# Causal mask of the diagonal blocks in the row-maximum pass: added by VectorE while it reduces, instead of by a TensorE product

## What was changed

On diagonal blocks TensorE no longer multiplies identity by mask into the bank; VectorE reads the scores from PSUM and the mask from SBUF, adds them, writes the sum in bf16 to a new 1 KB tile, `masked`, that nothing reads, and takes the row maximum of the sum in the same operation. Other blocks are reduced as before. The added last line has the instruction of the new operation encoded when the program is built.

```diff
@@ layout
+    v["masked"] = m("masked", 16 * KB, 1 * KB)
@@ pe_maxima
-    bank = v["p"][f"s1_{n % 2}"][:]
-    if g == t:
-        pe.matmul(bank, v["idn16"], v["amask"], start=True, stop=False)
-    pe.matmul(bank, v["Q"][:, h * 1024 + t * 128:h * 1024 + t * 128 + 128],
-              v["K"][h % 6][:, g * 512:(g + 1) * 512], start=(g < t), stop=True).then_inc(s["s1"], 1)
+    pe.matmul(v["p"][f"s1_{n % 2}"][:], v["Q"][:, h * 1024 + t * 128:h * 1024 + t * 128 + 128],
+              v["K"][h % 6][:, g * 512:(g + 1) * 512], start=True, stop=True).then_inc(s["s1"], 1)
@@ dve_maxima
-    dve.reduce_max(pm[:, t * 8 + g:t * 8 + g + 1], v["p"][f"s1_{n % 2}"][:], axis=AX).then_inc(s["mx"], 1)
+    top = pm[:, t * 8 + g:t * 8 + g + 1]
+    if g == t:
+        dve.tensor_tensor_reduce(v["masked"], v["p"][f"s1_{n % 2}"][:], v["amask"], 1.0, -3.0e38,
+                                 op0=ALU.add, op1=ALU.max, accum_out=top).then_inc(s["mx"], 1)
+    else:
+        dve.reduce_max(top, v["p"][f"s1_{n % 2}"][:], axis=AX).then_inc(s["mx"], 1)
@@ build
+    mybir.codegen_inst_isa_subclasses(nc)
```

## The computation

```python
q = rmsnorm(x @ wq_a.T) @ wq_b.T                   # 32 heads of 128, half of it with rotary positions
ckv, k_pe = split(x @ wkv_a.T)                     # 256 latent + 64 rotary
k_nope, v = split(rmsnorm(ckv) @ wkv_b.T)          # 32 heads of 64 and 128
scores = einsum('bqhd,bkhd->bhqk', q_full, k_full) * softmax_scale
scores = where(causal, scores, finfo.min)          # S = 4096
attn = softmax(scores, axis=-1)
x = layernorm(x + einsum('bhqk,bkhd->bqhd', attn, v).reshape(B, S, 4096) @ wo.T)
x = layernorm(x + gated_low_rank_ffn(x))           # 64 experts of rank 8, top 16
```

## Where the time went without the edit

| | |
|---|---|
| time, median of 3 runs | 2467.56 us (2465.27 to 2468.69) |
| profiled execution: span of the slowest core | 2464.3 us (cores 2453.3 to 2464.3) |
| granted TensorE clock, mean of the span | 0.970 to 0.972 |
| TensorE matmul busy, whole span | 2233.0 us (91%) |
| VectorE busy, whole span | 1273.4 us (52%) |
| ScalarE busy, whole span | 1158.2 us (47%) |
| chain that ended last | PE 84%, DVE 6%, issue 4%, DMA 3%, ACT 2% |
| stretch 1000 to 1500 us (attention): TensorE, VectorE, ScalarE busy | 473.23, 378.25, 359.88 of 500 us, clock 1.00 |
| mask products in the chain (line 552) | 2% of the span |
| score products of the first pass in the chain (line 553) | 7% |

### One profiled run, no edit

The page is one execution under the profiler, slowest core; times in us unless marked ns, Lnnn a source line. Parts: engine busy times, 40 slices in busy tenths (PEclk is TensorE's granted clock), DMA queues, the critical chain, the costliest instruction groups (busy, mean ns, idle before and its releaser), DMA issues.

```text
span 2464.3 us, 58546 instructions; the slowest of 8 cores (2453.3 to 2464.3 us)
## 1 busy us (share of the span) xinstructions
PE 2233.0 (91%) x20136; PEld 1376.4 (56%) x20488; DVE 1273.4 (52%) x2584; ACT 1158.2 (47%) x2049; POOL 229.8 (9%) x928
## 2 busy tenths in 40 slices
PE   4599999969999999999999999999989999998785
PEld 2256653426666666666666666666644444444342
DVE  0011125577777777777777777777502111113465
ACT  0021225637777777777777777776600000005554
POOL 1000015420000000000000000000001110000000
PEclk8799999979999999999999999999999999998898
DMA  9998884010000000000000000000066665562023
GB/s 154 167 152 136 135 130 69 1 19 2 2 2 2 2 2 2 2 2 2 2 2 3 2 2 3 2 2 2 2 120 144 132 146 119 110 126 45 35 103 137
DMA packets 31525, 137.30 MB, mean 56 GB/s; under 512 B 3600, under 2 KB 7952, under 8 KB 21264
## 3 DMA queue, kind: packets, MB, share of 16 engines
q0 software_dynamic: 17168, 99.76, 24.4%
q1 hardware_dynamic: 14080, 33.78, 3.9%
HBM read 216.50 MB, written 16.78 MB: 95 GB/s over the span
## 4 chain that ended last, share of the span: by engine, by line
PE 84%; DVE 6%; issue 4%; DMA 3%; ACT 2%; another core or an unknown queue 1%; DVEq 0%; POOLq 0%; POOL 0%; ACTq 0%
PE psE L713 17%; PE s L586 11%; PE pv L605 10%; PE s L553 7%; PE s L569 5%; PE psK L474 5%; PE wk L519 5%; PE psO L488 5%; PE psC L654 5%; PE psY L781 3%; PE wk L510 2%; DVE pm L1092 2%; PE psZ L755 2%; PE s L552 2%; DMA x<-x_r 2%
## 5 line engine op out<-in xcount | busy, mean ns | idle before, releaser
L1092 DVE TENSOR_REDUCE pm<-s 128x1 f32<-128x512 f32 x1152 | 788.6, 688 | 222.6 <-PE s L553 213.0
L915 ACT ACTIVATE P<-s 128x512 bf16<-128x512 f32 x1152 | 613.1, 597 | 170.9 <-PE s L586 154.9
L605 PE MATMUL pv<-Vx,P 128*128 128x129 bf16 x4608 | 448.7, 220 | 8.6 <-POOL P L443 0.3
L713 PE MATMUL psE<-wo,Q 128*128 128x512 bf16 x2007 | 441.7, 380 | 7.5 <-DMA wo<-wo_r 4.4
L605 PEld LDWEIGHTS pv<-Vx,P 128*128 128x128 bf16 x4608 | 333.7, 97 | 109.9 <-issue 1.0
L586 PE MATMUL s<-Q,K 128*128 128x128 bf16 (+3 forms) x4608 | 374.0, 215 | 3.3
L553 PE MATMUL s<-K,Q 128*128 128x512 bf16 x933 | 357.5, 384 | 8.2 <-DVE pm L1092 6.1
L586 PEld LDWEIGHTS s<-Q,K 128*128 128x128 bf16 x4608 | 288.6, 97 | 121.2 <-issue 66.3
L713 PEld LDWEIGHTS psE<-wo,Q 128*128 128x128 bf16 x2048 | 200.6, 98 | 248.3 <-issue 8.2
L1043 DVE TENSOR_TENSOR x<-psE,xres 128x512 bf16<-128x512 f32 x64 | 44.3, 692 | 366.0 <-PE psE L713 365.9
L905 ACT CAST Vx<-wk 128x512 bf16<-128x512 f32 x256 | 150.1, 586 | 146.5 <-PE wk L519 145.1
(11 more groups left out here) (125 smaller groups left out, 2032.1 us busy)
## 6 DMA issues: line engine op xcount, KB each, us to landing
x<-x_r POOLq DMA_DIRECT2D x32, 1024.0 KB, 24.4
wo<-wo_r POOLq DMA_DIRECT2D x32, 1024.0 KB, 8.6
xres<-x_own SPq DMA_DIRECT2D x16, 1024.0 KB, 9.9
out<-x SPq DMA_DIRECT2D x32, 512.0 KB, 3.0
wqa<-wqa_r POOLq DMA_DIRECT2D x4, 2048.0 KB, 79.0
wqb<-wqb_r POOLq DMA_DIRECT2D x4, 2048.0 KB, 24.4
A<-A_r POOLq DMA_DIRECT2D x32, 128.0 KB, 9.0
B<-B_r POOLq DMA_DIRECT2D x4, 1024.0 KB, 17.6
```

The source lines that it names most:

```text
L605: mm = pe.matmul(out, v["P"][n % RING][:, b * 128:(b + 1) * 128], v["Vx"][h % 2][:, kb * VSTRIDE:kb * VSTRIDE + 129], start=(kb == 0), sto ...
L713: mm = pe.matmul(p[f"psE{t}"][:], v["Q"][:, h * 1024 + t * 128:h * 1024 + t * 128 + 128], v["wo"][k % 3][:, j * 512:(j + 1) * 512], start= ...
L915: act.activation(v["P"][n % RING], v["p"][f"s2_{n % 3}"][:], AF.Exp, scale=SOFTMAX_SCALE).then_inc(s["ex"], 1)
L1092: dve.reduce_max(pm[:, t * 8 + g:t * 8 + g + 1], v["p"][f"s1_{n % 2}"][:], axis=AX).then_inc(s["mx"], 1)
```

## Expected

The prediction took TensorE to bound the attention stage: 52 us from 248 mask products minus 4 us given back leaves 48 us, so 2467.6 - 48 = 2419.6; it predicted 2420 us, range 2408 to 2442.

## On the chip

The kernel now needs 1.8% less time.

The changed kernel takes 0.982 of the time of the kernel before, with an interval of 0.980 to 0.984: about 2422 us against 2466.14 us (five runs), so about 44 us less. The median of all five runs of the changed kernel is 2473.41 us, because in three of them the cores of one die had a lower granted clock (0.909 to 0.953, against 0.97); the ratio leaves those runs out, and the undisturbed ones are 2421.56 and 2422.37 us.

What follows compares the result with a forecast made beforehand.

Steps and rivals of the forecast that it cites:

- TensorE bounds the attention stage: Attention stage: TensorE's rows follow with few gaps and VectorE mostly waits for scores, so removing 256 mask products shortens the path.
- Each product is worth 0.21 us: Attention loop: mask products overlap, so each takes 0.21 us of TensorE's order, not 0.38; 248 give about 52 us.
- The eight products of head 0: Ahead of the loop: VectorE's reductions of 0.69 us set the pace there, so removing these mask products counts for nothing.
- The fused operation costs 0.7 to 0.8 us: VectorE, diagonal blocks: sum with maximum replaces the 688 ns reduction; estimated from a 692 ns addition of PSUM and SBUF tiles.
- The smaller slack: Maximum pass: the margin between VectorE's bank release and TensorE's next product shrinks, giving back some 4 us.
- The sum: Whole kernel: 52 us gained minus 4 given back leaves 48 us, from 2467.6 to 2419.6 us.
- The way to the other side: VectorE's fused operation takes say 3 us, holding both score banks, so TensorE waits: about 2475 us or more; slower 0.05.
- the operation of twice the length, 1.4 us: VectorE, diagonal blocks: a fused operation this long would be mostly absorbed by the slack and give about 2435 us.

## Review

### Why the prediction was right, and which term was too small

**TensorE bounds the attention stage, so a mask product taken away gives its place back.** This held. With the products removed and plain reductions in place of the fused operation (no mask in the first pass at all), the kernel took 2418.01 us against 2464.94 us. With the fused operation added and the products kept it took 2467.89 us, ratio 1.0011. The main cause of the result is therefore the removal of the 248 identity-times-mask products that were woven into TensorE's full instruction order; VectorE's half of the change only makes it possible.

**Each product is worth 0.21 us.** This held, read as the distance from its start to the next product's start, not its listed duration of 0.38 us. The loop walks a head's 36 blocks in 12 steps; the five steps that hold one mask product and meet no new wait became shorter by 0.22 us each. The Trainium skill gives, on the page "TensorE: Matmul & The Clock Gate", in "Back-to-back issue gap", 216 ns as the isolated gap of a product of 512 columns at full clock; the trace agrees, with 0.21 to 0.22 us at a granted clock of 1.00. In the same section the Trainium skill has about 131 ns per product of 512 columns in a sustained stream; the trace does not agree, and its 0.21 us decides.

**The eight products of head 0, computed ahead of the loop, count nothing.** Not settled, and small: the stretch from the first product of that pass to the loop went from 36.9 to 35.7 us on core 1 and from 37.4 to 35.6 in the median of the eight cores, but with plain reductions and no mask product it was 37.1.

**The fused operation costs 0.7 to 0.8 us, about as a reduction.** It took 689 ns against 688, and a read of the accumulator of 83 ns that mostly overlaps. Beyond its duration it starts about 0.04 us later after its scores (0.525 us from their start, where a plain reduction takes 0.485; medians, last block of a head). In the loop it cost 3.1 us on core 1 and 4.3 on core 6, taken as the difference to plain reductions without mask.

**The smaller slack gives back about 4 us.** This term was mis-sized: it is about 11 us in the loop. The prediction had no row for its size. 248 products at 0.213 us would be 52.8 us, and the loop became shorter by 41.5 us (1250.5 to 1209.0 on core 1). Of the missing 11 us, 31 times 0.29 = 9 us are one wait at every head's start, and 31 times 0.05 = 1.6 us are a longer wait for the attention output's copy; the rest, under 1 us, was not traced. The prediction said that the change doesn't touch that copy's bank or its order. That is so, but on VectorE the fused operation of a diagonal block stands ahead of the copy and delays it.

At a head's start VectorE does the last block, then three small operations of the maxima, and only then block 0 of the next head, whose bank block 2 needs. From the last block's scores to the first product for block 2, TensorE's own products take 3.08 us with block 0's mask product and 2.87 without it. VectorE's chain takes 3.07 us with plain reductions: it just fitted before the change and no longer fits after it. With the fused operation it is 3.17, as that operation stands in the chain twice and starts some 0.04 us later each time. Of the lost 0.29 us, 0.20 are the order of VectorE's work, and 0.09 are the fused operation. With the small operations moved behind block 0's reduction, the changed kernel took 2412.13 us (ratio 0.9783 to the kernel before) and the step at the head's start fell from 3.16 to 2.87 us. The same move in the kernel before changed nothing (ratio 0.9995, the step stays at 3.30 us). So the wait became a loss by the change: TensorE got to the bank earlier, VectorE no earlier.

**The sum.** Forecast were 48 us and 2420 us; measured are about 44 us and 2422 us. The loop accounts for about 41. Outside it the cores differ by more than what is left: from before to after, core 1's span became shorter by 38.7 us and core 6's by 47.5. That the forecast came so near is in part luck: one term was some 7 us too small, and about 3 us outside the loop, which the forecast put at nothing and no run traced to a place, made up for part of it.

**The way to the other side**, an operation of several passes that holds both banks, did not occur: none of the 256 instances took longer than 0.693 us. The same number rules out the operation of twice the length, 1.4 us.

### What to carry to other kernels

Here, work taken from the engine that bounds a stage gave back the distance between starts, 0.21 us, and not the listed 0.38, as long as the next instruction was not held by another engine. Before adding up such savings, go once through the period of the loop, head start included, and look for the place where the other engine releases a bank just in time; there the saving is cut, and reordering that engine's small operations may recover it (8.9 us here). Comparing the lengths of the loop's steps in both traces found the place at once, where the total of TensorE's waits for the maxima's reductions, 1.7 us, did not.

### What the runs showed that was not expected

A wait can be present and cost nothing. In the kernel before, the weight load of block 2's mask product waited about 0.3 us in 30 heads (9.7 us in total) and no product started later, since the two products ahead of it were still streaming; the wait appears on the weight load and under "issue", not as a wait of TensorE on VectorE. When that wait grew to 0.6 us per head in the changed kernel (19.6 us in the row of that line), only about 0.3 of each 0.6 us was lost. VectorE's sum with a maximum over a PSUM and an SBUF operand, 128x512, took 689 ns, no more than the maximum alone, 688 ns. Its cost was in its start: about 0.04 us later after the scores that it reads. It lengthened the step at a head's start, where two of them stand in the chain, by 0.09 us, and the step of the attention output's copy, where one does, by 0.05.
